# Attention in a four-layer graph network: how three turned blocks of probabilities are grouped when they leave PSUM

**Profiler page.** The page is one execution under the profiler, slowest core; times in us unless marked ns, Lnnn a source line. Parts: engine busy times, 40 slices in busy tenths (PEclk is TensorE's granted clock), DMA queues, the critical chain, the costliest instruction groups (busy, mean ns, idle before and its releaser), DMA issues.

```text
span 601.9 us, 9427 instructions
## 1 busy us (share of the span) xinstructions
PE 581.3 (97%) x3462; PEld 537.9 (89%) x3462; DVE 405.4 (67%) x743; ACT 271.2 (45%) x452; POOL 222.1 (37%) x256
## 2 busy tenths in 40 slices
PE   3999999999999999999999999999999999999996
PEld 3899999999999997778999999888789999888885
DVE  6999986767778668998878644423895333525455
ACT  5433344332354459997355644422464333424211
POOL 6968888876779925666001000000110000000013
PEclk9999999999999999999999999999999999999999
DMA  9999666679985792002635544534163333553002
GB/s 241 327 329 225 121 141 119 128 178 244 243 179 145 114 166 33 2 2 36 140 106 105 138 139 134 176 111 124 35 106 106 116 110 124 177 174 106 1 22 84
DMA packets 109548, 79.84 MB, mean 133 GB/s; under 512 B 46761, under 2 KB 101924, under 8 KB 109504
## 3 DMA queue, kind: packets, MB, share of 16 engines
q1 hardware_dynamic: 95872, 62.21, 37.8%
q0 software_dynamic: 13424, 17.02, 15.0%
q10 hardware_dynamic: 208, 0.03, 0.0%
HBM read 72.26 MB, written 6.98 MB: 132 GB/s over the span
## 4 chain that ended last, share of the span: by engine, by line
PE 83%; DVE 8%; ACT 5%; issue 2%; DMA 1%; DVEq 0%; ACTq 0%
PE ps L1370 25%; PE ps L1371 24%; PE ps L1372 24%; PE ps L1465 3%; ACT b_hi L760 2%; DVE b_lo L1072 2%; PE ps L1651 1%; PE ps L1666 1%; DVE stats L935 1%; PE ps L1721 1%; DVE x_sb L1250 1%; ACT tmp L753 1%; DVE b_lo L1241 1%; DMA x_sb<-in_x_dram 1%; ACT cells_own L765 0%
## 5 line engine op out<-in xcount | busy, mean ns | idle before, releaser
L1370 PE MATMUL ps<-a_hi,ring_hi 128*128 128x384 f32 (+1 forms) x320 | 107.4, 336 | 0.5 <-DVE a_lo L978 0.5
L1372 PE MATMUL ps<-a_lo,ring_hi 128*128 128x384 f32 (+1 forms) x320 | 107.0, 334 | 0.0
L1371 PE MATMUL ps<-a_hi,ring_lo 128*128 128x384 f32 (+1 forms) x320 | 106.9, 334 | 0.0
L929 DVE TENSOR_TENSOR ring_lo<-raw,ring_hi 128x1024 fp32r<-128x1024 f32 (+2 forms) x56 | 67.3, 1219 | 54.6 <-ACT ring_hi L622 54.5
L622 ACT ACTIVATE ring_hi<-raw 128x1024 fp32r<-128x1024 f32 (+2 forms) x56 | 57.5, 1046 | 57.7 <-PE ps L1372 57.7
L515 POOL DMA_INDIRECT cells<-rows,place x48 | 74.6, 1554 | 20.0 <-issue 12.5
L922 DVE STREAM_TRANSPOSE ps<-raw 128x1024 f32<-128x1024 f32 x56 | 70.0, 1251 | 0.2
L931 DVE TENSOR_TENSOR ring_lo<-ps,ring_hi 128x1024 fp32r<-128x1024 f32 x56 | 67.3, 1204 | 3.9 <-ACT ring_hi L627 3.9
L1371 PE MATMUL ps<-ring_hi,d_act 128*128 128x512 f32 (+2 forms) x172 | 66.1, 384 | 0.0
L1370 PE MATMUL ps<-b_hi,ring_hi 128*128 128x384 f32 x192 | 64.8, 337 | 0.0
L1372 PE MATMUL ps<-b_lo,ring_hi 128*128 128x384 f32 x192 | 64.2, 334 | 0.0
(11 more groups left out here) (267 smaller groups left out, 1311.2 us busy)
## 6 DMA issues: line engine op xcount, KB each, us to landing
raw<-in_L_gnn_W_dram SPq DMA_DIRECT2D x22, 512.0 KB, 3.8
raw<-in_L_gnn_W_self_dram SPq DMA_DIRECT2D x16, 512.0 KB, 4.4
raw<-in_L_gnn_W_neigh_dram SPq DMA_DIRECT2D x16, 512.0 KB, 4.1
cells<-d_act POOLq DMA_DIRECT2D x24, 192.0 KB, 6.6
raw<-in_L_gnn_wq_dram SPq DMA_DIRECT2D x32, 128.0 KB, 4.9
raw<-in_L_gnn_wiq_dram SPq DMA_DIRECT2D x32, 128.0 KB, 5.7
raw<-in_L_gnn_wk_dram SPq DMA_DIRECT2D x32, 128.0 KB, 2.8
raw<-in_L_gnn_wik_dram SPq DMA_DIRECT2D x32, 128.0 KB, 2.9
```

The costliest lines, as they stand in the source:

```text
L929: eng.tensor_tensor(d, r, as32(h), ALU.subtract).then_inc(w_lo, 1)
L1370: eng.matmul(out_, l[0], r[0], start=first, stop=False)
L1371: eng.matmul(out_, l[1], r[0], start=False, stop=False)
L1372: return eng.matmul(out_, l[0], r[1], start=False, stop=last)
```

**Timings so far.**

| what | value |
|---|---|
| median of 3 runs | 604.63 us (603.93 to 605.89) |
| the profiled execution's own time | 603.67 us |
| its span in the trace | 601.9 us |
| granted TensorE clock, mean | 0.998 |
| TensorE busy | 581.3 us (97%) |
| VectorE busy | 405.4 us (67%) |
| ScalarE busy | 271.2 us (45%) |
| GpSimd busy | 222.1 us (37%) |
| the two changed lines, L760 and L1072 | first at 228.8 us, last at 282.5 us |

**Reference program.**

```python
q2 = (q @ wiq.T + biq).reshape(N, H, D).transpose(1, 0, 2)     # k2, v2 likewise
scores = jnp.einsum('hnd,hmd->hnm', q2, k2) * scale + mask[None]
attn = jax.nn.softmax(scores, axis=-1)
out = jnp.einsum('hnm,hmd->hnd', attn, v2)
out = out.transpose(1, 0, 2).reshape(N, OUT_F)
return out @ wo.T + bo
```

**Modification.** Both helpers walk over a head's three blocks in two groups. The groups were blocks 0 and 1, then block 2; they become block 0, then blocks 1 and 2 (NT is 3). Waits and increments follow the group.

```diff
             def probs_hi(h):
-                for j, n in ((0, 2), (2, 1)):
+                for j, n in ((0, 1), (1, NT - 1)):
                     eng.wait_ge(pt_up, h * NT + j + n)
                     k = h % 2 * NT + j
                     eng.activation(b_t[0][:, k:k + n, :], ps[:, 4 + j:4 + j + n, 0:N], ACT.Copy).then_inc(pt_hi, n)
...
             def probs_lo(h):
-                for j, n in ((0, 2), (2, 1)):
+                for j, n in ((0, 1), (1, NT - 1)):
                     eng.wait_ge(pt_hi, h * NT + j + n)
                     k = h % 2 * NT + j
                     eng.tensor_tensor(b_t[1][:, k:k + n, :], ps[:, 4 + j:4 + j + n, 0:N],
```

**Outcome.** Change in run time: +0.27%.

| what | before | after |
|---|---|---|
| median of 20 runs | 604.66 us (603.53 to 605.89) | 606.24 us (605.02 to 607.89) |
| ratio of after to before, 95% interval | | 1.0027 (1.0020 to 1.0034) |
| the profiled execution's own time | 603.67 us | 606.22 us |
| its span in the trace | 601.9 us | 604.4 us |
| granted TensorE clock, mean | 0.998 | 0.997 |

A forecast was written before the change was run, and what follows sets the result against it. The prediction took TensorE, ScalarE and VectorE to share the limit in attention, each busy over 21 of 22 us. It added 0.5 us for the last head and zero elsewhere to 604.6, giving 605.1 us, range 604.1 to 606.4.

The forecast's parts named there:

- the step on the last head: Head 15: double copy and double subtraction after the third block end at 283.55 instead of 283.04, costing 0.5 us.
- the step on the two heads before it: Heads 13 and 14, where turning is also split: other work covers nearly all of the delay, adding nothing to the sum.
- The change adds no work: Every head: one double and one single copy (805, 484 ns) and subtraction (952, 545 ns) before and after; only order moves.
- Nothing in the middle of the stage: Mid attention, three blocks turned in one go: VectorE comes late anyhow and little idle time can be won; put at zero.
- The rival of the prediction: Every head: VectorE waits 0.26 us behind the double copy, 4.2 us in all, 608.8 us; slower by over 0.3%: chance 0.10.

**Why the time rose by 1.6 us where 0.5 was forecast.**

The measured 606.24 us lies inside the range that was given, 604.1 to 606.4 us, but by 0.16 us only. The forecast loss was 0.5 us and the measured one 1.6, and no term of the working led to the upper edge of the range. That the range held is luck: the step on the last head was right, the step on the two heads before it was wrong and made most of the loss.

The main cause: in the last three heads TensorE turns blocks 0 and 1, runs output matmuls, then turns block 2, and the new groups put blocks 1 and 2 into one copy and one subtraction. Both now wait for block 2, and block 1 of the next head cannot be turned until they are done. The stretch of attention, from the first copy of probabilities to the last copy of a head's product, was 57.32 us before and 58.96 us after. With the new groups in those three heads alone it was 58.82 us; with them in the other thirteen alone it was 57.34 us and the time 604.87 us, against 604.71 before.

Point by point:

- "The change adds no work": right. ScalarE and VectorE are busy as long as before within 0.2 us, and a double and a single copy take 0.81 and 0.48 us, a double and a single subtraction 0.95 and 0.55 us, as before.
- "Nothing in the middle of the stage": right, and shown. A pair of heads takes 7.19 us with either grouping. ScalarE is busy for 21.5 of 22 us there, so a copy that could start sooner has no idle time to move into, and VectorE comes to the subtraction late enough not to wait.
- "0.5 us in the last head, from the double copy and subtraction behind the third block": right. With the new groups in the last head alone the stretch grew by 0.59 us and the time was 605.67 us, ratio 1.0013 (1.0002 to 1.0024).
- "For the two heads before it other work covers nearly all": this term failed. It was put at zero and measured 0.9 us (58.82 with three heads against 57.91 with one). I compared each engine's work within a head and did not follow the block's PSUM bank into the next one. Block 1's bank had been free early, with block 0's; in the new groups it is free last. For one head this makes a loop: block 1 turned, output matmuls, block 2 turned, double copy 0.81 us, double subtraction 0.96 us, block 1 of the next head. Between the last two double subtractions it took 3.61 us, where it was 2.90 before. TensorE stood idle for 0.44 and 0.65 us before its second block in heads 14 and 15, and had no other matmuls placed there. The delays add up along the loop: measured from the last exponential ahead of attention's first copy, the subtractions of heads 13, 14 and 15 end 0.58, 0.85 and 1.56 us later than before. That they travel through the bank is read from these waits; no run gave block 1 a bank of its own.
- What the output matmuls do in that loop was shown by moving them: with block 0 turned ahead of them and blocks 1 and 2 together behind, the loop was 2.90 us again and the kernel took 605.30 us, ratio 1.0008 (0.9997 to 1.0019). 1.23 of 1.64 us of stretch are the mismatch of the two splits.
- The remaining 0.41 us also stood with matched splits; 0.09 us of it is only that the stretch starts earlier with the new groups. There the head's last piece is the double subtraction, and in head 13 it already ended 0.43 us later than the single one used to; in heads 14 and 15 it was 0.33 us, no more. The larger piece in last place, behind the third block, would explain this. That is argued from the timeline; no run took it apart, and the time of that kernel is not distinct from before.
- The rival of the prediction, that VectorE waits behind the double copy in every head for 4.2 us in all, did not come about: it waits for a copy three times, 2.8 us in all, and only in the last three heads.

The loss is small and still clear of noise: 0.27%, with an interval of 0.20 to 0.34% about the 0.3% up to which the prediction called it no change.

The Trainium skill's page "Perfetto Trace Analysis", section "Matmuls", says that independent groups of matmuls should rotate through PSUM banks so that copying one out overlaps the matmuls of the next. This case agrees: in the kernel before, the last head's double copy (280.71 to 281.52 us) ran beside output matmuls that began at 280.37. It adds a condition: a copy that spans two banks overlaps nothing that TensorE runs between filling the one and the other (ScalarE idle before the double copies: 2.4 us after, 0.6 before).

**What to carry to other kernels.**

Where one engine fills several buffers with other work between them, and another empties them in groups, let a group end where the filler turns to other work; here a group that spanned that point cost 1.2 us in three heads. Follow a buffer until it is filled again, not only until its reader is done: a delay inside one head came back through the bank that the next head needed. In a stretch where the emptying engines were full, the order of large and small pieces was worth nothing (0.02 us in thirteen heads). At the drain a large piece in last place may cost a little: 0.3 us of the trace were left that way, not distinct from noise in the time.

**What the runs showed of the hardware.**

Nothing unexpected. A copy of one bank took 484 ns and of two 805 ns on ScalarE, which gives, as an estimate from these two sizes, (805 - 484) / 384 = 0.84 ns per column and 0.16 us for each instruction. The order of the two didn't matter in mid attention: single and double together took 1.17 to 1.20 us either way round (in the first two heads 1.19 to 1.20 before, 1.21 to 1.23 after). The Trainium skill's page "ScalarE: Activation LUTs", section "What ACT_TABLE_LOAD costs", gives 0.833 ns per column and 186 ns for an activation with immediate scale and bias. The slope agrees with the trace; the fixed part is 484 - 0.836 x 384 = 163 ns here.
